# Doubled keys loaded by DMA instead of copied by GpSimd, and loops written out in full, in a fused decoder kernel

**Trace summary.** One profiled execution on the slowest core, in us unless ns is written; L12 is line 12 of the kernel. 1 busy time (PEld: TensorE's weight loads), 2 busy tenths in 40 slices (PEclk: granted clock), 3 DMA queues, 4 the chain that ended last, 5 costly groups with the idle time before them and its releaser, 6 DMA issues. The chain is left out here.

```text
span 2690.2 us, 46738 instructions
## 1 busy us (share of the span) xinstructions
PE 2522.3 (94%) x14137; PEld 2047.3 (76%) x14153; DVE 1801.6 (67%) x3409; ACT 1310.7 (49%) x3163; POOL 991.4 (37%) x1362
## 2 busy tenths in 40 slices
PE   7999999979999999999999989999989999999797
PEld 6888888868777787877787767888867878888543
DVE  4333333359989898989898977644445555555698
ACT  3111111139888888888888872100123222221298
POOL 1222222226655566556665652111110101010297
PEclk9999999989999999999999989999988999999899
DMA  5333334332322223322222225443321222212265
GB/s 180 128 123 120 119 119 162 117 125 73 89 80 82 80 82 94 109 81 80 82 84 83 87 66 186 175 163 126 124 86 63 75 83 75 82 62 79 103 224 205
DMA packets 126747, 293.04 MB, mean 109 GB/s; under 512 B 10289, under 2 KB 34097, under 8 KB 126513
## 3 DMA queue, kind: packets, MB, share of 16 engines
q1 hardware_dynamic: 126512, 290.23, 32.1%
HBM read 155.98 MB, written 117.44 MB: 102 GB/s over the span
## 5 line engine op out<-in xcount | busy, mean ns | idle before, releaser
L966 POOL TENSOR_SCALAR prob<-prob,factor 128x512 f32<-128x512 f32 (+3 forms) x768 | 434.1, 584 | 394.0 <-DVE factor L912 394.0
L840 ACT ACTIVATE prob<-ps_s,neg_max 128x512 f32<-128x512 f32 (+3 forms) x768 | 483.0, 629 | 76.2 <-DVE neg_max L888 75.2
L746 PE MATMUL ps_s<-kT,qT 128*128 128x512 f32 (+2 forms) x1536 | 472.3, 390 | 35.5 <-ACT prob L840 18.2
L888 DVE TENSOR_REDUCE neg_max<-ps_s 128x1 f32<-128x512 f32 (+3 forms) x768 | 422.5, 551 | 93.9 <-PE ps_s L751 54.3
L923 DVE TENSOR_TENSOR pT_lo<-ps_t,pT_hi 128x512 fp32r<-128x512 f32 (+2 forms) x640 | 383.5, 600 | 5.3 <-ACT pT_hi L853 5.0
L853 ACT ACTIVATE pT_hi<-ps_t 128x512 fp32r<-128x512 f32 (+2 forms) x640 | 367.2, 574 | 29.4 <-PE ps_t L787 25.5
L787 PE MATMUL ps_t<-ident_r,prob_words 128*128 128x128 f32 x2304 | 302.5, 241 | 23.7 <-DVE pT_lo L923 21.8
L787 PEld LDWEIGHTS ps_t<-ident_r,prob_words 128*128 128x128 f32 x2304 | 261.6, 141 | 61.1 <-DVE pT_lo L923 26.5
L802 PE MATMUL ps_o<-pT_hi,v_sb 128*128 128x512 f32 (+2 forms) x640 | 265.8, 415 | 7.6 <-ACT y_both L859 7.6
L746 PEld LDWEIGHTS ps_s<-kT,qT 128*128 128x128 f32 x1536 | 238.2, 195 | 39.5 <-ACT prob L840 19.9
L369 ACT ACTIVATE split<-rot 128x1536 fp32r<-128x1536 f32 x32 | 47.6, 1489 | 442.9 <-POOL rot L462 442.9
(11 more groups left out here) (186 smaller groups left out, 4905.0 us busy)
## 6 DMA issues: line engine op xcount, KB each, us to landing
qkv<-split SPq DMA_DIRECT2D x32, 1536.0 KB, 6.3
qk_sb<-qkv SPq DMA_DIRECT2D x15, 2560.0 KB, 10.8
x_in<-x SPq DMA_DIRECT2D x64, 512.0 KB, 3.3
x_in<-in_x SPq DMA_DIRECT2D x32, 512.0 KB, 6.9
y_low<-y_both SPq DMA_DIRECT2D x128, 128.0 KB, 2.5
yT<-y_sb SPq DMA_DIRECT2D x128, 128.0 KB, 2.3
x_res<-in_x SPq DMA_DIRECT2D x32, 512.0 KB, 3.6
x<-x_res SPq DMA_DIRECT2D x32, 512.0 KB, 2.6
```

What stands on the lines that cost most here:

```text
L746: last = nc.tensor.matmul(out[:, 0:wide], qT[:, parity, tt * P:(tt + 1) * P], kT[:, group, part, first:first + wide], start=(part == 0), s ...
L840: nc.scalar.activation(prob[c][:, parity, i, first:first + width], ps_s[n % S_RING][:, 0:width], ACT.Exp, bias=neg_max[:, parity, p:p + 1] ...
L888: nc.vector.tensor_reduce(neg_max[:, parity, p:p + 1], ps_s[n % S_RING][:, 0:width], axis=AX.X, op=ALU.max, negate=True).then_inc(max_read ...
L966: nc.gpsimd.tensor_scalar(row, row, factor[:, parity, p:p + 1], 1.0, ALU.mult, ALU.mult).then_inc(p_normed, 1)
```

**Old kernel.**

| | us |
|---|---|
| median of 3 runs | 2692.66 (2688.7 to 2695.64) |
| the profiled execution | 2692.01, span 2690.2 |
| PE busy | 2522.3 (94%) |
| VectorE (DVE) busy | 1801.6 (67%) |
| ScalarE (ACT) busy | 1310.7 (49%) |
| GpSimd (POOL) busy | 991.4 (37%) |
| PE busy in 1020 to 1180 us (attention) | 152.53 of 160 |
| PE busy in 1180 to 1340 us (attention) | 146.26 of 160 |

**Task.**

```python
x: (4, 1024, 1024)              # B, T, D; 16 query heads, 4 key/value heads of 64
q = rope((x @ Wq).reshape(b, t, 16, 64))
k = rope((x @ Wk).reshape(b, t, 4, 64))
v = (x @ Wv).reshape(b, t, 4, 64)
att = einsum('bthgd,bshd->bhgts', q.reshape(b, t, 4, 4, 64), k) / sqrt(64)
att = softmax(where(causal, att, -inf))
y = einsum('bhgts,bshd->bthgd', att, v).reshape(b, t, 1024)
x = layernorm(x + y @ Wo)
...
```

**Patch.** The four GpSimd instructions per group that write `k_twice` go away. In their place the DMA queue issues four loads per group from `qkv`, one for each part and each copy: 128 x 8 pieces of 64 numbers each. The first group's loads stand ahead of the queue's first step; each later group's stand in the step that loads the queries and keys of the group after it, behind that load. Every `Fori` of the kernel becomes a Python loop, so its turns are written out.

```diff
-            with engine.Fori(2, NG + 1) as g:
+            for g in range(2, NG + 1):
                 for n in range(of):
                     step(g, n)
...
+            def load_k_twice(g, i):
+
+                after(sp, k_ready, count(g, NK, NK // GROUPS * i))
+                keys = rows_of(g, i)[:, :, GROUP * 2 * DH:(GROUP + 1) * 2 * DH].rearrange("p t (e d) -> p t e d", d=DH)
+                for part in range(2):
+                    for twice in range(2):
+                        sp.dma_start(k_twice[:, :, part, twice, :].bitcast(F32), keys[:, :, part, :]).then_inc(k_doubled, 16)
...
                 if h % GROUP == 0 and active(g, h, HEADS) and not is_first(g, h // GROUP):
                     load_qk(g, h // GROUP)
+                before = (g - 1) * GROUPS + h // GROUP - 1
+                if h % GROUP == 0 and 0 < before < NG * GROUPS:
+                    load_k_twice(before // GROUPS + 1, before % GROUPS)
...
+            load_k_twice(1, 0)
             run(sp, step, HEADS, HEADS)
...
-                    after(pe, k_doubled, count(g, GROUPS, group + 1))
+                    after(pe, k_doubled, count(g, GROUPS, group + 1) * 64)
...
-            def double_k(g, group):
-                wait_loaded(pool, g, group, staging.k_loaded)
-
-                after(pool, k_ready, count(g, NK, NK // GROUPS * group))
-                for part in range(2):
-                    pool.sem_inc(K.pool_passed, 1)
-                    src = qk_sb[group][:, :, GROUP, part, :].bitcast(F32)
-                    for twice in range(2):
-                        last = nc.gpsimd.tensor_scalar(k_twice[:, :, part, twice, :], src, 1.0, 1.0, ALU.mult, ALU.mult)
-                last.then_inc(k_doubled, 1)
...
-                if h % GROUP == 0 and active(g, h, HEADS):
-                    double_k(g, h // GROUP)
-                    if isinstance(g, int) and g == 1 and h == GROUP:
-                        pool.sem_clear(finished.numbers())
+                if g == 2 and h == 0:
+                    pool.sem_clear(finished.numbers())
```

More of the change, by code:

```diff
@@ L233, in over_batches @@
             body(1)
-            with engine.Fori(2, B) as b:
+            for b in range(2, B):
                 body(b)
@@ L720, in load_next @@
                 sp.wait_ge(qk_transposed, (NG - 1) * NI + items_before(GROUP * SLOT))
-                sp.wait_ge(k_doubled, (NG - 1) * GROUPS + 1)
                 for r in range(Y_RING):
@@ L1088, in run @@
                 step(1, t)
-            with engine.Fori(2, B + 1) as b:
+            for b in range(2, B + 1):
                 for t in range(NT):
@@ L1452, in over_batches @@
             body(1)
-            with eng.Fori(2, B) as b:
+            for b in range(2, B):
                 body(b)
@@ L1900, in run @@
                     step(g, k)
-            with engine.Fori(peeled + 1, NG + 1) as g:
+            for g in range(peeled + 1, NG + 1):
                 for k in range(G):
```

**Predicted.** The prediction took TensorE (PE) to set the pace in attention, busy about 150 of every 160 us. It summed 2693 + 306 (stalls) + 6 (first load) - 65 (gain) = 2940 us, range 2840 to 3030 us.

**Outcome.** Run time went up by 6.3%.

The changed kernel takes 2863.43 us (median of 5 runs, 2862.47 to 2868.32), the kernel before 2694.67 us (median of 5 runs). The ratio is 1.0633, with a 95% interval of 1.0618 to 1.0648: the change makes the kernel 6.3% slower, about 169 us.

The account below looks back on a forecast made before the run.

Parts of the forecast that it names:

- The late request: Attention, DMA queue: the doubled keys are asked for about 1 us after PE needs them.
- the load in front: Attention, DMA queue: the next group's 2560 KB of queries and keys, ahead of the doubled keys, take 10.9 us to land.
- The size of the stall: Attention, PE at its first key transposition: 1 + 10.9 + 8.5 = 20.4 us a group, 306 us for 15 groups.
- the keys' own transfer: Attention, DMA: 4 x 256 KB in 4096 pieces of 256 bytes add about 8.5 us a group.
- PE's clock: PE's clock, already low after gaps, was claimed to cost about the same as before.
- The hidden gain: Time taken away, attention and the other stages' loop turns: about 65 us, if all lies on PE's path.
- GpSimd's doubling: Attention: doubling the keys lengthens the stretch that holds VectorE; removing it gives 15 groups x 2.4 us = 36 us.
- seven turns of the attention loop: Attention loop's turns: PE gap of 3.05 us with no wait shown; removal gives 7 x 3 us = 21 us.
- the other loops: Turns of the other stages' loops: writing them out gives some 10 us.
- the way to the other side: Attention queue gets to the loads well ahead of PE, leaving only the gain: 2628 us; chance of faster 0.05.
- The first group's load: First group's doubled keys, now behind the last projection stores: adds some 6 us.
- where it started: Whole kernel: the time before the change, from which the forecast sum starts, taken as 2693 us.

**Why the prediction was right, and where it missed.**

**The main cause.** The change makes the kernel slower because the doubled keys are asked for after TensorE (PE) already needs them, behind 2560 KB of the next group's data, so that PE stands about 15 us in nearly every group. The changed kernel's trace has 232.5 us of PE waiting for the doubled keys, in 16 waits: 14.9 to 15.7 us in fourteen groups, 9.8 us in the first and 8.2 us in the last. With nothing altered but the place of the loads on the queue, one head earlier, one 9.7 us wait was left and the kernel took 2613.51 us instead of 2863.43.

**The late request, forecast from the order on the queue: right.** The prediction said that the queue gets to the loads about 1 us after PE needs the doubled keys. Measured in one group: PE arrives at 928.56 us, the load in front is issued at 929.77 us, 1.2 us later.

**The size of the stall: the step that missed.** The forecast was 1 us for the late request, 10.9 us for the load in front and 8.5 us for the keys' own transfer, 20.4 us a group and 306 us in 15 groups. The changed kernel's trace has 222.7 us in these 15. In the group looked at, 1.2 us passed until the first issue, 9.5 us until the load in front had landed, and 4.7 us more until the last doubled keys had: 15.4 us. The mis-sized term is the 8.5 us for the keys' own transfer, which came from the guess that a piece of 256 bytes takes nearly as long as one of 512. The trace has 218 GB/s for the small pieces, so 1 MB takes 4.8 us. In fourteen groups that is about 53 us too much, and the 1.4 us of the load in front another 20 us. The last group has no next group and so no load in front of its keys: it waited 8.2 us where the forecast counted 20.4, 12 us too much. Together, less 3 us for the slightly later request, that is 82 of the 83 us by which the stalls were over-sized. The Trainium skill, in "DMA: Bandwidth & Descriptors", section "Why small descriptors are slow (HBM only)", gives a descriptor of 256 bytes a 27% overhead on the DMA engine's internal bus. Here the pieces of 256 bytes moved at 218 GB/s and those of 2560 bytes at about 410, which is 47% less, so the direction agrees and the measured loss is larger.

**What the two transfers cost apart.** With the doubled keys put in front of the 2560 KB, and nothing else altered, the wait was 8.1 us a group and the kernel took 2766.61 us. So taking the large load away from in front gives back 7.2 us, less than the 9.5 us it took to land, and the keys alone cost, with the late request, 8.1 us and not 1.2 + 4.7: behind the large load part of their own time is hidden.

**PE's clock, forecast to cost about the same as before: wrong.** The granted clock from 700 to 1500 us is 0.95 in the kernel before, 0.88 after the change and 1.00 with the keys asked for early. The last two kernels differ by 250 us, of which the waits for the keys are 232.5 - 9.7 = 223 us. The other 27 us go with the clock, which stands at its 1.2 GHz level for some 5 us after the two stalls looked at: for the same work PE is busy for 2514.5 us in the changed kernel and for 2484.7 us with the keys asked for early.

**The hidden gain, forecast at 65 us: the mechanism right, its parts off.** The forecast was 36 us for GpSimd's doubling, 21 us for seven turns of the attention loop and 10 us for the other loops. With the keys asked for early, the change is worth 76 us (2689.48 to 2613.51), part of it clock. This is the case that the prediction named as the way to the other side, at 2628 us. Four kernels split it. Writing out the loops alone gives 15.7 us; in the kernel before the trace shows five gaps at the attention loop's turns, 15.0 us in all. Taking the doubling off GpSimd alone, with the keys asked for early, gives 39.2 us, near the forecast of 15 x 2.4 = 36. Both give 76.0 us, 21 more than the sum. Some 7 of the 21 us are PE's busy time, which falls by 8.1, 22.5 and 37.6 us in these three kernels; the clock from 700 to 1500 us is 0.96, 0.98 and, with both, 1.00. That the rest comes from the gaps at the loop's turns and VectorE's waits covering each other fits the waits (VectorE's and ScalarE's rise when only the loops are written out, the gaps rise when only the doubling goes), but no run shows it by itself. The other stages' loops gave less than the 10 us forecast: from the first product of the output projection to the last of the feed-forward it is 1071.2 us before and 1069.7 us after, and attention starts 2.4 us sooner.

**The first group's load, forecast at 6 us:** PE waits 9.8 us for it in the changed kernel.

**The balance.** Against the 2689.48 us of the kernel before: +223 us for 15 late loads, +27 us that go with the clock behind them, -76 us for what the change takes away (the first load's wait is inside this). The sum of 174 us is the distance to 2863.43 us by construction, as the last two terms are worked out from these times; against the 2694.67 us of the kernel before in the runs beside the changed kernel it is 169 us. The forecast of 2940 us came out 77 us too high: 83 us too much for the stalls, 27 us left out for the clock, 17 us too little for the gain (59 after the first load, where it is 76), and about 3 us for where it started. That the miss was not larger is in part luck: the clock, left out, took back a third of the error in the stalls.

**Why VectorE stood.** In the kernel before, a VectorE instruction of 128x4 numbers took 5.53 us, from 863.06 to 868.59 us, and GpSimd worked without a break until 868.58 us, at the end on the four instructions that write the doubled keys. PE waited 4.08 us behind it:

```profile
862.96 2.05 POOL L966 TENSOR_SCALAR prob<-prob,factor 128x512 f32<-128x512 f32 x4
863.06 5.53 DVE L900 TENSOR_TENSOR neg_row_max<-neg_max 128x4 f32<-128x4 f32 x1
864.98 1.26 POOL L974 TENSOR_TENSOR y_sb<-y_both,y_low 64x512 f32<-64x512 f32 x1
...
869.82 1.22 PE L746 MATMUL ps_s<-kT,qT 128*128 128x512 f32 x2 [4.08 <-ACT prob L840]
```

With the doubling gone the longest such instruction took 1.6 us. By the Trainium skill, "SBUF — State Buffer", section "Who interferes with whom", a VectorE instruction with two SBUF inputs contends with a GpSimd instruction that reads SBUF, for a shared port that only one of them holds at a time. The trace agrees, and here the wait lasted over nine GpSimd instructions in a row. It does not always last so long: at 733.97 us the same instruction took 0.60 us while GpSimd worked without a break from 731.73 to 735.92 us, and it was the next one (128x8, 3.96 us from 735.56 us) that ended only with the doubling, at 739.5 us. What lets the one through and holds the other is not shown.

**What to carry to other kernels.**

Before a copy on an idle engine is replaced by a DMA, set the time at which the queue's program reaches the new load against the time at which the consumer needs it, and count what is issued in front of it. A queue fed in program order is held by the waits of its other work, so the place of the load in that order decided here between 6.3% slower and 2.9% faster than the kernel before. Look for a part of a change that is good by itself: here 76 us of gain was hidden under the stall, and its two halves were worth more together than one by one.

**What the runs showed that was not expected.**

- The queue's issuing engine was held by small pieces behind a large load: the four loads of doubled keys took 9.67 us to issue behind the 2560 KB, and 3.2 to 3.8 us where nothing large was in front (three issues looked at in other kernels, and the last group's here).
- The gaps at the hardware loop's turns grew here when another wait was taken from the same place: PE's gaps that no engine explains went from 15.0 us (5 of them, at most 3.3) to 24.0 us (6, at most 4.3) when the doubling left GpSimd. Writing out the loops was worth 15.7 us with the doubling in place and 36.7 us (2650.25 to 2613.51) without it.
- PE's gaps cost more here than their own length: over 800 us of attention the clock was 0.95 with PE busy for 749.92 us (the kernel before), and 1.00 with it busy for 787.08 us (the keys asked for early).
